# Packed edge columns, and one-hot factors made once per loop body, in a graph message-passing kernel

## The diff under test

The three inner columns of a group of tiles (each 0 to 96) are packed into one integer, low + 128 * middle + 16384 * high, by a small matrix in the setup, and this integer becomes the twelfth word of each row of twelve that TensorE already loads ahead of its nine steps. The load of eight column registers is gone; `edges()` unpacks its word with six register operations. On VectorE the small factors `hot_b`, `hot_a` and `hot_bv` are made once for the 36 steps of a body, not for 18 steps in each iteration, and the load of `bases` moves behind the issue of the first `hot_cell`.

```diff
@@ -262,6 +262,7 @@
         base_col = small[:, 112:112 + TBLK]
         col_raw = small[:, 128:128 + TBLK]
         pair_col = small[:, 432:432 + TBLK]
+        col_pack = edge_t[:, 5256:5256 + P // GROUP_TILES]
         col_c = small[:, 144:144 + TBLK]
         gap = small[:, 160:160 + TBLK + 1]
         step_back = small[:, 176:176 + TBLK]
...
@@ -867,11 +868,9 @@
             for b in range(TBLK):
                 mm = pe.matmul(flat[1][64:65, 32 + b * 16:48 + b * 16], base_col[:, b:b + 1], ident[:, ::GROUP_TILES], start=True, stop=True)
             mm.then_inc(S["rows_up"], 1)
-            for c in range(2):
-                pe.wait_ge(S["diff_taken"], c + 1)
-                for j in range(min(8, TBLK - 8 * c)):
-                    mm = pe.matmul(banks[32:33, c, j * 64:(j + 1) * 64], col_c[:, 8 * c + j:8 * c + j + 1], ident[:, ::PAIR], start=True, stop=True)
-                mm.then_inc(S["rows_up"], 1)
+            for b in range(TBLK):
+                mm = pe.matmul(flat[1][0:1, 256 + b * 16:272 + b * 16], col_c[:, b:b + 1], col_pack, start=True, stop=True)
+            mm.then_inc(S["rows_up"], 1)
 
             pe.wait_ge(S["need_ready"], 1)
             for j in range(PER):
...
@@ -961,11 +960,10 @@
                 pe.sem_inc(S["group_done"], 4)
                 first_regs = [registers(pe, QUART, f"first{u}_") for u in range(2)]
                 last_regs = [registers(pe, QUART, f"last{u}_") for u in range(2)]
-                tile_regs = [registers(pe, TILES_IT // PAIR, f"tile{u}_") for u in range(2)]
+                col_regs = [[registers(pe, 4, f"col{u}_{k}_") for k in range(2)] for u in range(2)]
                 pe.wait_ge(S["words_taken"], WORDS)
                 with pe.Fori(0, ITERS // 2) as it:
                     row = words[:, bass.ds(it, 1), :].rearrange("p a k -> p (a k)")
-                    tiles = tile_words[:, bass.ds(it, 1), :].rearrange("p a k -> p (a k)")
                     for u in range(2):
                         i = it * 2 + u
 
@@ -985,9 +983,16 @@
                                 pe.lower_val(a * 4 + PSUM_BASE)
                             return at
 
-                        def edges(k):
+                        def edges(k, packed):
                             bank = 2 * u + k
-                            col = [0] + [pe.snap(g, donate=True, min_val=0, max_val=EDGE_COLS - SPREAD) for g in tile_regs[u][4 * k + 1:4 * k + 4]]
+                            low, middle, high, rest = col_regs[u][k]
+                            pe.reg_alu(rest, packed, COL_UNIT, ALU.python_divide)
+                            pe.reg_alu(low, rest, -COL_UNIT, ALU.mult)
+                            pe.reg_alu(low, low, packed, ALU.add)
+                            pe.reg_alu(high, rest, COL_UNIT, ALU.python_divide)
+                            pe.reg_alu(middle, high, -COL_UNIT, ALU.mult)
+                            pe.reg_alu(middle, middle, rest, ALU.add)
+                            col = [0] + [pe.snap(g, donate=True, min_val=0, max_val=EDGE_COLS - SPREAD) for g in (low, middle, high)]
                             for c in col[1:]:
                                 pe.lower_val((c + bank * 512) * 4 + (PSUM_BASE + BANKS * 2048) if bank else c * 4 + (PSUM_BASE + BANKS * 2048))
                             pe.wait_ge(batch_landed[bank], it * 16 + 16)
...
@@ -1004,12 +1009,11 @@
                         at = slots(first_regs[u][0:HALF])
                         pe.wait_ge(S["hot_ready"], i + 1)
                         steps(0, at, first_regs[u][HALF:HALF + 2])
-                        pe.load(tile_regs[u], tiles[:, u * 8:u * 8 + 8])
-                        edges(0)
+                        edges(0, first_regs[u][QUART - 1])
                         pe.load(last_regs[u], row[:, 2 * QUART * u + QUART:2 * QUART * (u + 1)])
                         at = slots(last_regs[u][0:HALF])
                         steps(1, at, last_regs[u][HALF:HALF + 2])
-                        edges(1)
+                        edges(1, last_regs[u][QUART - 1])
 
             def rounds():
                 pe.sem_inc(R["summed"], 4)
...
-                act.wait_ge(S["rows_up"], c + 2)
-                n = min(512, NTILE // PAIR - c * 512)
-                act.activation(tile_words.rearrange("p a k -> p (a k)")[:, c * 512:c * 512 + n], banks[32:33, c, 0:n], ACT.Copy).then_inc(S["words_taken"], 1)
+            quarts = words.rearrange("p a (q k) -> p a q k", k=QUART)
+            act.wait_ge(S["rows_up"], 2)
+            act.activation(quarts[:, :, :, QUART - 1], flat[1][0:1, 256:256 + NGROUP].rearrange("p (a q) -> p a q", q=4), ACT.Copy).then_inc(S["words_taken"], 1)
             act.wait_ge(S["stats_ready"], 1)
             act.activation(std[:, :], mean_var[:, :, 1], ACT.Sqrt, bias=eps).then_inc(S["std_ready"], 1)
-            act.wait_ge(S["rows_up"], 4)
+            act.wait_ge(S["rows_up"], 3)
...
@@ -1337,6 +1339,10 @@
             dve.tensor_tensor(keys, shifted, src_rows_i, ALU.bitwise_or).then_inc(S["keys_ready"], 1)
             for b in range(TBLK):
                 dve.tensor_scalar(cmp16[:, b, :], iota2k[:, 0:MARKS], markw[:, b:b + 1], None, ALU.is_gt).then_inc(S["cmp_ready"], 1)
+            link(dve.tensor_scalar(col_pack, ident[:, 3 * PAIR::GROUP_TILES], float(COL_UNIT), None, ALU.mult))
+            link(dve.tensor_tensor(col_pack, col_pack, ident[:, 2 * PAIR::GROUP_TILES], ALU.add))
+            link(dve.tensor_scalar(col_pack, col_pack, float(COL_UNIT), None, ALU.mult))
+            dve.tensor_tensor(col_pack, col_pack, ident[:, PAIR::GROUP_TILES], ALU.add)
             dve.tensor_scalar(sel8, iota8, kcol[:, 0:1], None, ALU.is_equal)
             dve.tensor_scalar(sel2, iota2, kcol[:, 0:1], None, ALU.is_equal)
             dve.wait_ge(S["base_up"], 1)
...
+            dve.tensor_scalar(col_c, col_raw, 0.0, float(EDGE_COLS - SPREAD), ALU.max, ALU.min)
             dve.tensor_tensor(tile_diff, tile_rows, pair_col.unsqueeze(2).broadcast_to([P, TBLK, P]), ALU.subtract).then_inc(S["diff_ready"], 1)
-            link(dve.tensor_scalar(col_c, col_raw, 0.0, float(EDGE_COLS - SPREAD), ALU.max, ALU.min))
 
             dve.wait_ge(S["weights_up"], 1)
...
@@ -1490,29 +1496,32 @@
                 def add_edges(at, bank):
                     dve.tensor_tensor(edge_t[:, at], edge_t[:, at], edge_ps[bank], ALU.add).then_inc(S["edge_free"], 1)
                 def body(it, first):
-                    of_body = registers(dve, 4, "first_base" if first else "base")
-                    dve.load(of_body, bases[:, 0:4] if first else bases[:, bass.ds(it * 4, 4)])
-                    at = [dve.snap(g, donate=True, min_val=0, max_val=NPAD) for g in of_body]
+                    whole = slice(0, STEPS_ROW) if first else bass.ds(it * STEPS_ROW, STEPS_ROW)
+
+                    def along(tab, rows):
+                        return tab[:, whole].unsqueeze(1).broadcast_to([P, rows, STEPS_ROW])
+                    dve.tensor_tensor(hot_b, iota_b, along(b_tab, LO_B), ALU.is_equal).then_inc(S["b_ready"], 1)
+                    dve.tensor_tensor(hot_a, iota_a, along(a_tab, LO_A), ALU.is_equal)
+                    dve.wait_ge(S["b_ready"], it + 1)
+                    dve.tensor_tensor(hot_bv, hot_b, along(val_tab, LO_B), ALU.mult).then_inc(S["bv_ready"], 1)
                     for u in range(2):
                         i, n = it * 2 + u, STEPS_IT
                         steps = slice(u * n, u * n + n) if first else bass.ds(it * STEPS_ROW + u * STEPS_IT, n)
+                        mine = slice(u * n, u * n + n)
                         of_tiles = slice(i * TILES_IT, (i + 1) * TILES_IT) if first else bass.ds(i * TILES_IT, TILES_IT)
-
-                        def along(tab, rows):
-                            return tab[:, steps].unsqueeze(1).broadcast_to([P, rows, n])
-                        dve.tensor_tensor(hot_b[u][:, :, 0:n], iota_b[:, :, 0:n], along(b_tab, LO_B), ALU.is_equal).then_inc(S["b_ready"], 1)
-                        dve.tensor_tensor(hot_a[u][:, :, 0:n], iota_a[:, :, 0:n], along(a_tab, LO_A), ALU.is_equal)
-                        dve.wait_ge(S["b_ready"], i + 1)
-                        dve.tensor_tensor(hot_bv[u][:, :, 0:n], hot_b[u][:, :, 0:n], along(val_tab, LO_B), ALU.mult).then_inc(S["bv_ready"], 1)
                         if not first:
                             dve.wait_ge(S["step_done"], it * (2 * STEPS_IT) + (u - 1) * STEPS_IT)
                         dve.tensor_tensor(hot_cell[u][:, 0:n, :].rearrange("p s (c k) -> p s c k", k=2),
                                           iota16[:, 0:CELLS].rearrange("p (c k) -> p c k", k=2).unsqueeze(1).broadcast_to([P, n, CELLS // 2, 2]),
                                           cell_tab[:, steps, :].unsqueeze(2).broadcast_to([P, n, CELLS // 2, 2]), ALU.is_equal)
-                        dve.wait_ge(S["bv_ready"], i + 1)
+                        if u == 0:
+                            of_body = registers(dve, 4, "first_base" if first else "base")
```

(42 more changed lines are left out.)

## The program it belongs to

```python
def layer0(h, edge_attr, src, dst, W, b):
    agg_src = segment_sum(h[src], dst, 6250)
    agg_edge = segment_sum(edge_attr, dst, 6250)
    return relu(concatenate([h, agg_src, agg_edge], axis=1) @ W.T + b)

def sage(x, src, dst, W_l, b_l, W_r):
    agg = segment_sum(x[src], dst, 6250) / maximum(degree, 1)[:, None]
    return agg @ W_l + b_l + x @ W_r

h = maximum(layernorm(x), 0)
x = x + layer0(h, edge_attr, src, dst, L0_W, L0_b)
h = maximum(layernorm(x), 0)
h1 = relu(sage(h, src, dst, W1_l, b1, W1_r))
x = x + relu(sage(h1, src, dst, W2_l, b2, W2_r))
```

## The kernel as it stood

| | |
|---|---|
| time, median of 3 | 1580.8 us (1579.15 to 1582.48) |
| profiled execution: time | 1577.42 us |
| profiled execution: span | 1575.7 us |
| mean granted TensorE clock | 0.965 of full |
| PE busy (matmuls) | 1411.5 us, 90% |
| PEld busy (weight loads) | 1257.7 us, 80% |
| DVE busy (VectorE) | 836.2 us, 53% |
| ACT busy (ScalarE) | 463.2 us, 29% |
| POOL busy (GpSimd) | 656.8 us, 42% |
| the chain that ended last | PE 52%, POOL 24%, issue 11%, ACT 3% |

### Its profile

The page is one execution under the profiler, slowest core; times in us unless marked ns, Lnnn a source line. Parts: engine busy times, 40 slices in busy tenths (PEclk is TensorE's granted clock), DMA queues, the critical chain, the costliest instruction groups (busy, mean ns, idle before and its releaser), DMA issues.

```text
span 1575.7 us, 36820 instructions
## 1 busy us (share of the span) xinstructions
PE 1411.5 (90%) x12165; PEld 1257.7 (80%) x12166; DVE 836.2 (53%) x2017; ACT 463.2 (29%) x1425; POOL 656.8 (42%) x767
## 2 busy tenths in 40 slices
PE   5574999999999898898999999899999989999866
PEld 5462999998998888887888877688888868888755
DVE  4856888888888787773355554432222222222111
ACT  0281012345567666663223322211111110000000
POOL 2321000001111111113637777534777755577772
PEclk9796999999999999999999999999999999999988
DMA  5004677878888887886535554555565565566562
GB/s 156 18 22 127 186 206 215 227 226 237 239 246 243 243 246 232 245 243 216 196 105 193 197 179 144 157 192 163 197 204 194 190 175 182 191 222 212 176 173 63
DMA packets 284676, 294.53 MB, mean 187 GB/s; under 512 B 19413, under 2 KB 250016, under 8 KB 284624
## 3 DMA queue, kind: packets, MB, share of 16 engines
q1 hardware_dynamic: 235541, 213.75, 43.1%
q0 software_dynamic: 26016, 69.24, 15.8%
q10 hardware_dynamic: 23067, 10.89, 2.4%
HBM read 245.70 MB, written 48.11 MB: 186 GB/s over the span
## 4 chain that ended last, share of the span: by engine, by line
PE 52%; POOL 24%; issue 11%; ACT 3%; DMA 2%; DVE 1%; ACTq 0%; DVEq 0%; POOLq 0%
POOL shared L820 24%; PE edge_banks L998 19%; PE edge_banks L1035 15%; PE banks L979 10%; PE edge_banks L994 4%; DMA shared<-g_rows,list_src 2%; PE edge_banks L1066 1%; ACT own L1173 1%; PE banks L1053 1%; ACT shared L1210 1%; ACT g_even L1170 0%; PE banks L927 0%; ACT edge_t L1163 0%; POOL edge_t L793 0%; ACT banks L1205 0%
## 5 line engine op out<-in xcount | busy, mean ns | idle before, releaser
L820 POOL DMA_INDIRECT shared<-g_rows,list_src x555 | 541.4, 975 | 275.3 <-issue 170.7
L1035 PE MATMUL edge_banks<-g_even,shared 128*128 128x257 f16 (+1 forms) x3822 | 448.9, 275 | 5.4 <-DMA shared<-counts 4.5
L1035 PEld LDWEIGHTS edge_banks<-g_even,shared 128*128 128x128 fp8e3 x3822 | 374.9, 98 | 65.9 <-issue 4.7
L998 PE MATMUL edge_banks<-shared 128*128 128x128 f32 x2744 | 339.9, 276 | 0.0
L998 PEld LDWEIGHTS edge_banks<-shared 128*128 128x128 f32 x2744 | 323.7, 193 | 0.0
L800 POOL DMA_DIRECT2D counts<-shared x156 | 76.4, 490 | 506.1 <-ACT shared L1210 477.2
L1210 ACT ACTIVATE shared<-banks 128x392 uint16<-128x392 f32 x312 | 153.9, 494 | 292.8 <-PE banks L979 287.1
L1577 DVE SCALAR_TENSOR_TENSOR shared<-edge_banks,shared,own 128x128 f32<-128x128 f32 x98 | 34.4, 351 | 385.6 <-PE edge_banks L1035 336.2
L1035 PE MATMUL edge_banks<-shared 128*128 128x256 f16 x1911 | 226.0, 272 | 0.9 <-DVE own L1559 0.9
L1509 DVE TENSOR_TENSOR shared<-iota,shared 128x3528 f16<-128x3528 f16 x98 | 195.6, 1996 | 47.5 <-PE banks L979 47.2
L1035 PEld LDWEIGHTS edge_banks<-shared 128*128 128x128 fp8e3 x1911 | 185.5, 97 | 31.5 <-DVE own L1559 1.2
(11 more groups left out here) (269 smaller groups left out, 1069.4 us busy)
## 6 DMA issues: line engine op xcount, KB each, us to landing
shared<-in_edge_attr SPq DMA_DIRECT2D x195, 512.0 KB, 4.2
shared<-counts SPq DMA_DIRECT2D x117, 784.0 KB
counts<-shared POOLq DMA_DIRECT2D x156, 196.0 KB, 3.5
shared<-g_rows,list_src POOLq DMA_INDIRECT x555
shared<-hot_rows SPq DMA_DIRECT2D x20, 304.0 KB, 3.7
g_rows<-g_even SPq DMA_DIRECT2D x1, 3136.0 KB, 15.6
g_rows<-shared ACTq DMA_DIRECT2D x49, 64.0 KB
g_rows<-g_even ACTq DMA_DIRECT2D x49, 64.0 KB
```

The lines of the kernel that those rows point to most:

```text
L820: pool.indirect_dma_start(ring_g[k % 2][:, t, 0:2 * D], None, g_rows[r], bass.IndirectOffsetOnAxis(ap=list_src[:, at + t:at + t + 1], axis ...
L998: mm = pe.matmul(edge_wide[bank][:, :, at], ring[:, bank * GROUP_TILES + j, :], hot_dst[u][:, k, (j - 1) * SPREAD:j * SPREAD].unsqueeze(1) ...
L1035: mm = pe.matmul(acc[s][:, 0:wide], stream8[slot][:, order[h], :], G[r % 2][:, order[h], 0:wide], start=h == 0, stop=h == BLOCKS - 1, skip ...
```

## Forecast, written ahead of the run

The prediction took TensorE to set the build loop's pace: 29 us from the removed load less 5 us for register operations showing, 24 us, gave 1557 us, range 1546 to 1577 us; VectorE's saving was off the path.

## Timing with the edit

Faster: a run takes 2.6% less time than it did.

The changed kernel takes 1539.0 us (median of 4, 1537.9 to 1542.97) against 1580.12 us before (median of 4): ratio 0.9742, 95% interval 0.9721 to 0.9763, so 41 us faster. The profiled execution took 1542.97 us, its span is 1541.2 us, at a mean granted clock of 0.971.

The account below looks back on a forecast made before the run.

Parts of the forecast that it names:

- TensorE sets the pace, and what VectorE saves is mostly slack: Build loop: TensorE hardly waits for VectorE, VectorE waits 36.2 us for TensorE in 79 iterations; only TensorE's savings count.
- the 57 us that VectorE was to save: Build loop, 49 bodies: 474 ns a body from small operations plus 0.70 us from the base load, off the path.
- The load costs 0.30 us an iteration, 29 us in all: First half, first step to first edge matmul: 1.07 us with the load, 0.77 us without; 0.30 us times 98.
- 5 us for what shows of the six register operations: Ahead of the edge matmuls in both halves: single register operations cheap and mostly hidden, 5 us allowed.
- The way to a slower kernel, the unpacking outlasting the queued matmuls by 0.30 us in each half: First half gains nothing, second loses 0.30 us x 98 = 29 us, giving 1610 us; slower was given 0.10.

## Looking back

### Why the gain was larger than predicted

The main cause of the measured 41 us is the load of eight column registers that is gone from TensorE's instruction stream. Taking it out, with the unpacking put in, is worth 34 us where VectorE's part is in both kernels (1579.4 to 1545.3 us), and 31 us where it is in neither (1579.1 us before, 1548.0 us with the packed columns alone). All of these kernels but the one of 1579.1 us carry a few register operations more than the change, which takes 1539.0 us: the values that TensorE and ScalarE wait for are bounded below by 1 in them. VectorE's part alone, the load still in, left the time where it was (1579.4 us). In the traces the interval from the first step matmul to the first edge matmul of the first half falls from 1.26 to 0.85 us on average, some 41 us over 98 iterations. The build loop as a whole is 38 us shorter, and the rounds behind the build are the same to 0.1 us. The two traced executions are only 34.5 us apart, the start of the loop being 3.9 us later in the one after, so the last few microseconds of the 41 are not accounted for.

- **TensorE sets the pace, and what VectorE saves is mostly slack: right, with a few microseconds open.** VectorE's small operations shrank as forecast (1063 ns a body, 1050 forecast) and its load of bases went from 27.4 to 5.3 us of idle time in some 450 us. Of the 57 us that VectorE was to save hardly any shows in the time: alone the part was worth 0.3 us the wrong way, within its interval, and on top of the packing 3 to 5 us, with overlapping intervals. The kernels compared in the first case differ by the register operations too, whose cost, 6 us at most, could hide as much gain.
- **The load costs 0.30 us an iteration, 29 us in all: this is the step that failed, by its size.** The 0.30 us was read from one iteration at 408 us, and 29.1 us of idle time without a releaser were taken for the same sum. That they agreed was chance: in that very iteration the idle time is 0.14 us (the steps end at 409.86 us as shown, the edges start at 410.00), which would make 14 us. The iteration was not typical either: in the first half of the build the interval is mostly 1.15 and 0.85 us in turn for the two iterations of a body, and from about 450 us on many are 1.4 to 2.1 us. This is the trace of before at 565 us (start and length in us, operation, count, idle time before it):

```profile
564.96 0.96 PE L979 MATMUL banks<-shared 128*128 128x196 f16 x9
566.66 0.48 PE L994 MATMUL edge_banks<-shared 128*128 128x128 f32 x2 [0.74 <-issue]
...
568.54 0.93 PE L979 MATMUL banks<-shared 128*128 128x196 f16 x9
569.31 0.41 PE L994 MATMUL edge_banks<-shared 128*128 128x128 f32 x2
```

  Here it is 1.70 us with the load and 0.77 us without. The mean over all is 0.42 us above that of after, where 0.30 us was forecast: 41 us in place of 29. And the idle column leaves out what the modelled ends of matmuls cover: the step matmuls are shown 0.93 us long where the next group starts after 0.77 us, so the first 0.16 us of every gap are not idle in the page. Start-to-start intervals, averaged over the loop, had the number.
- **5 us for what shows of the six register operations: 2.4 us, and in another place.** Behind the nine steps they show nothing: with the change the interval is 0.77 to 0.80 us in most iterations. The other three intervals of an iteration (edges of the first half, steps and edges of the second) grew by 2.4 us together over the build: 6 us more ahead of the next iteration's steps, 4 us less ahead of the second half's. How much of the 6 us is register operations and how much waiting was not separated. So the forecast's 29 - 5 = 24 us stands against 40.8 - 2.4 = 38.4 us in the loop. Right behind a load the same operations do show: with one load put back ahead of the unpacking the kernel took 1603.1 us, 58 us over the same kernel without it (1545.3 us), though the load that the change removed was worth 34 us (1579.4 against 1545.3 us).
- **The way to a slower kernel, the unpacking outlasting the queued matmuls by 0.30 us in each half: did not come.** Such a cost exists (an interval of 1.52 us with a load and the unpacking behind it, against 1.23 us with a load alone), but without a load there the queued matmuls cover it.

What the load costs was then tried by its place. Moved up beside the other load at the head of the iteration, it made the kernel 13 to 15 us slower (1592.2 us, against 1579.4 us with the load in its old place): the interval from the first step matmul to the first edge matmul fell from 1.23 to 0.83 us, and the one ahead of the steps rose from 1.98 to 2.62 us. So the load's own time is estimated at 0.6 us or more, of which the nine queued steps had hidden a part; the fourteen edge matmuls, already covering one load, hid none of the second. The Trainium skill, "DMA: Bandwidth & Descriptors", section "Latency and other measured facts", gives a `tensor_load` a floor of about 600 ns; the +0.64 us of the moved load agrees with it. In these traces a load shows only where the matmuls ahead of it are used up: the load of twelve words behind the fourteen edge matmuls leaves no gap (the next steps start 1.57 us after the first of the fourteen, which are shown 1.73 us long), the load of eight behind the nine steps leaves one. The Trainium skill, "Perfetto Trace Analysis", section "Sequencer Loop", says that the sequencer pushes engine instructions into a queue and starts control instructions itself; the traces agree with that.

Why the load shows with more in the second half of the build (an interval of 1.35 to 1.52 us before, against 1.05 to 1.18 us in the first half) is settled only in part. The traffic of the edge features is not the reason: with one tile loaded of eight, DMA share 0.37 in place of 0.82 in 550 to 600 us, the interval was still 1.39 to 1.45 us, and the time moved by 0.1% (1575.0 us, against 1576.7 us before). A part of the long intervals comes at the same iterations in different kernels: the 57th, 59th and 63rd have 1.69, 1.68 and 2.07 us before and 1.17, 1.17 and 1.39 us after, where most others of after have 0.77 to 0.80 us. The 79th shows what stands there: the last four of the nine step matmuls wait until ScalarE has cleared their bank. First before, then after:

```profile
608.12 0.62 PE L979 MATMUL banks<-shared 128*128 128x196 f16 x5
609.25 0.56 PE L979 MATMUL banks<-shared 128*128 128x196 f16 x4 [0.52 <-ACT banks L1205]
610.79 0.48 PE L994 MATMUL edge_banks<-shared 128*128 128x128 f32 x2 [0.98 <-issue]
```

```profile
583.26 0.62 PE L977 MATMUL banks<-shared 128*128 128x196 f16 x5
584.40 0.56 PE L977 MATMUL banks<-shared 128*128 128x196 f16 x4 [0.52 <-ACT banks L1207]
585.05 0.48 PE L999 MATMUL edge_banks<-shared 128*128 128x128 f32 x2
```

The wait is the same in both. Behind it the edge matmuls start 1.54 us later with the load (609.25 to 610.79) and 0.65 us later without it (584.40 to 585.05), so the load shows here with 0.89 us more than the unpacking that took its place. Other long intervals of before, such as the one of 1.74 us in the 95th iteration, have no such clear next to them, and what makes them long stays open.

### What to carry to other kernels

In this loop a register load costs what the work queued ahead of it does not cover, and two loads in a row are not covered by what covers one. Pack what it brings into words that another load brings anyway, and unpack with register operations where no load is right ahead of them. Size such a gap from start-to-start intervals averaged over the whole loop, not from one iteration or from the idle column.

### What the runs showed of the hardware

- A load of eight registers on TensorE, put beside a load of twelve behind fourteen queued matmuls, added 0.64 us an iteration (2.62 against 1.98 us). Behind step matmuls that had just waited for ScalarE it showed, in one iteration, with 0.89 us more than the unpacking that replaced it (1.54 against 0.65 us).
- Six register operations, two of them divisions, add some 0.3 us to the interval when they stand behind a load (1.52 against 1.23 us), and nothing that shows behind nine queued matmuls (0.77 to 0.80 us).
- Cutting the DMA traffic of the build from 240 to 87 GB/s (550 to 600 us) did not lower that load's cost (the interval with it averaged 1.28 us, against 1.23 us with the full traffic) and moved the kernel's time by 0.1%.
